# A six-stage decoder on one core: two expert layers split over two PSUM banks, constants queued behind the input rows, and extra products in the first stages

## The chip, the cores and the metric

The kernel runs on one core of a Trainium2 chip. The metric is the device time of one launch in microseconds (us), taken as the median of several runs. Besides the timed runs there is one profiled execution, from which the page and the trace come.

## The reference

For each of 16 independent batches of 128 tokens by 128 features, six blocks are applied, each followed by a residual sum and a layer norm. Cut to what matters:

```python
x = _layernorm(x + _L0_attn_ref(x, ...))          # 16 heads of 8, relu weights
x = _layernorm(x + _L0_xattn_ref(ctx, x, ...))    # queries from x, keys and values from 77 context rows
x = _layernorm(x + _L0_ffn_ref(x, ...))           # 16 experts, each picks 32 tokens
x = _layernorm(x + _L1_attn_ref(x, ...))          # decay mixing, then a gated MLP
x = _layernorm(x + _L1_xattn_ref(x, ctx, ctx, ...))
x = _layernorm(x + _L1_ffn_ref(x, L1_ffn_weight)) # ternary weights

# the expert block (_L0_ffn_ref): for each expert e its 32 chosen tokens tok
h = relu(tok @ w1[e] + b1[e])
h = relu(h @ w2[e] + b2[e])
y = (h @ w3[e] + b3[e]) * gate    # added back at the chosen tokens
```

Everything is in float32.

## The kernel before

The 16 batches share four slots (`SLOTS = 4`): batch b uses the buffers of slot b % 4. Each slot owns one PSUM tensor `ps{s}` of 128 rows by 1024 columns, which is two banks of 512 columns (`BANK = 512`). A batch is a sequence of phases on each of four engines: TensorE (PE, 69 phases), VectorE (DVE), ScalarE (ACT) and GpSimd (POOL). Each phase is a piece of a Python generator between two `yield`s. The order in which the phases of different batches stand on an engine is written out by hand, one hexadecimal digit a phase, in `ORDERS`; the change leaves it as it is. Each phase waits for marks of other engines (`ready(...)` on PE, `act.wait_ge(*mark(...))` on ACT) and ends with a mark of its own (`did(...)`), counted in one semaphore for each engine and slot. An engine works off its instructions in order, so a phase that waits holds up all that is behind it on that engine.

**The beginning.** SP issues the loads of the first four batches' rows (`load(b, b)`, L284), then five large pieces of the weights (L295). ACT issues a small load of the identity and `pick` (L406), the first weights `qkv1` (L408), and the rest of the constants, 920.5 KB (L409, semaphore `const_loaded`). PE runs two products on zeros (`WARM = 2`, L893), then, in the order 0, 1, 3, 2, transposes the rows of the four batches as they come (`x1_turned`, helper at L845). ACT copies them out (`x1t_ready`, helper `move`, L420) in the order 0, 3, 2, 1. PE then runs the query, key and value products (L911 to L913) for batches 1, 0, 3, 2. Batch 0 adds seven transposes of constant rows, for which PE waits for `const_loaded`. Then come the attention scores of the first block (`group_scores`, L860), each half of which ACT (L420) and DVE (L647) carry from PSUM to SBUF, and the weighted sums (`narrow_sums`, L870). POOL waits for `const_loaded` before its first phase (L360), and DVE before the masking of the queries (`q1_apart`, L643).

**The expert layers.** A layer is 16 products of 32 rows by 128 columns, four of them side by side in one group g (L1066). All four groups write into the second bank. When the layer is done (`e1_done` to `e3_done`), ACT adds the bias and clips, in four operations of 128 columns (L497), and signals once. PE transposes the four groups into the first bank (`turn_four`, L845), and ACT copies them out as one operation of 512 columns (L420). After the third layer the four groups are summed into 128 columns with the gated choice matrix (L1097, `y3_ready`). "moe1" and "moe2" are the transposes after the first and the second layer.

Of the kernel before, what the change touches and what calls it, by code (L numbers as in the profile page):

```python
# [34 lines left out]
BANK = 512  # L35
# [21 lines left out]
def offsets(parts):  # L57
    at, out = 0, {}
    for name, n in parts:
# [58 lines left out]
             "h5t_ready tanh_u x5t_ready q5t_ready m5t_ready p5_ready0 p5_ready1 o5_moved o5t_ready x6t_ready").split(),  # L118
# [11 lines left out]
             "x6_turned y6_ready").split(),  # L130
# [4 lines left out]
def decoder(nc, rows_in, weights, const, out):  # L135
# [3 lines left out]
    with held:  # L139
# [90 lines left out]

        def thirds(t, rows=128):
            return t[0:rows, :].rearrange("p (q e c) -> p q e c", q=H // 2, e=3)
# [49 lines left out]
        def _(sp):  # L282
            def load(b, s):
                sp.dma_start(inputs[s][:, :], rows_in[bass.ds(b, 1), :, :].rearrange("b p n -> (b p) n")).then_inc(sem(f"x_loaded{s}"), 16)  # L284
# [5 lines left out]
            for b in range(1, SLOTS):  # L290
                load(b, b)
            at = WEIGHT_AT[PIECES[0]][1]
# [111 lines left out]
        def _(act):  # L404
# [4 lines left out]
            act.dma_start(cst[:, first:CONST_COLS], const[:, first:CONST_COLS]).then_inc(sem("const_loaded"), 16)  # L409
# [64 lines left out]
            def q2(b, s):  # L474
# [17 lines left out]
                for layer in range(3):  # L492
                    func, last = (ACT.Identity, "e3_moved") if layer == 2 else (ACT.Relu, f"e{layer + 1}_relu")
                    act.wait_ge(*mark(f"e{layer + 1}_done", b))
                    for g in range(4):
                        cols = slice(BANK + g * D, BANK + (g + 1) * D)
                        r = act.activation(prob[s][:, cols], p[:, cols], func, bias=bias[layer][:, g:g + 1])  # L497
                    r.then_inc(*did(last, b))
                    yield
                    if layer < 2:  # L500
                        move(prob[s][:, 0:BANK], p[:, 0:BANK], f"moe{layer + 1}_turned", b, f"moe{layer + 1}t_ready")
                        yield
# [338 lines left out]
        def _(pe):  # L841
            mm = pe.matmul

            def turn(out_, src):
                return pe.transpose(out_, src, row("ident", src.shape[0])[:, 0:src.shape[0]])  # L845
# [56 lines left out]
            def q0(b, s):  # L902
                p = ps[s]
                pe.wait_ge(sem(f"x_loaded{s}"), loads(b, s))
                turn(p[:, 0:D], xin[s][:, :]).then_inc(*did("x1_turned", b))
                yield
# [132 lines left out]
            def q2(b, s):  # L1039
# [21 lines left out]
                def layer(k):  # L1061

                    for g in range(4):
                        for j in range(4):
                            e = 4 * g + j
                            r = mm(p[32 * j:32 * j + 32, BANK + g * D:BANK + (g + 1) * D], prob[s][:, e * TOPK:(e + 1) * TOPK], weight(f"exp{k}", e * D, (e + 1) * D), start=True, stop=True)  # L1066
                    r.then_inc(*did(f"e{k}_done", b))
# [21 lines left out]
                ready("e2_relu", b)  # L1089
                turn_four(prob[s][:, BANK:2 * BANK]).then_inc(*did("moe2_turned", b))  # L1090
# [4 lines left out]
                ready("e3_moved", b)  # L1095
                for g in range(4):
                    r = mm(p[:, 0:D], prob[s][:, 3 * BANK + g * S:3 * BANK + (g + 1) * S], prob[s][:, BANK + g * D:BANK + (g + 1) * D], start=(g == 0), stop=(g == 3))  # L1097
# [176 lines left out]
```

## Time and profile before

| | |
|---|---|
| median of 3 runs | 722.18 us (720.54 to 726.77) |
| profiled execution, its own time | 726.24 us |
| its span, first to last instruction | 724.4 us (1.8 us lie outside) |
| PE busy | 681.0 us, 94% |
| DVE busy | 533.2 us, 74% |
| ACT busy | 336.4 us, 46% |
| POOL busy | 181.1 us, 25% |
| mean granted TensorE clock | 0.971 |

PE busy is the time with a product under way, PEld the time of loading stationary operands, which overlaps it. A busy PE need not be at its peak. The granted clock is 1.00 for 2.4 GHz and 0.50 for 1.2 GHz. In the profile each float32 product shows as two instructions (LDWEIGHTS and MATMUL twice), a transpose as one.

### The profile page before, as it was taken

The numbers are of one execution on the slowest core, as the hardware profiler recorded it, in microseconds if no ns is written. First come the engines' busy times: TensorE is split into PE (matmuls) and PEld (weight loads), VectorE is DVE, ScalarE is ACT, GpSimd is POOL, SyncE is SP. The second block draws the span as 40 slices with busy tenths as digits, with TensorE's granted clock in tenths as the row PEclk, the third lists the DMA queues.
The fourth block names the chain that finished last, engine by engine and source line by source line (L and its number), as shares of the span: only waits on it lengthen the run. The fifth ranks groups of instructions, "written<-read, shape, count | busy, mean of one in ns | idle before, by whom it ended". The sixth has DMA issues, their size and how long they took to land.

```text
span 724.4 us, 25651 instructions
## 1 busy us (share of the span) xinstructions
PE 681.0 (94%) x10942; PEld 522.1 (72%) x10942; DVE 533.2 (74%) x1872; ACT 336.4 (46%) x912; POOL 181.1 (25%) x530
## 2 busy tenths in 40 slices
PE   6999988999899999899999999999999999989996
PEld 4478866777567788677767788777776778776774
DVE  1584898777567869987677877987767786897753
ACT  1454545533354554553454455454345455445332
POOL 6040011233133201222342301222323320122222
PEclk7799999999999999999999999999999999999995
DMA  9400000000000000000000000000000000000000
GB/s 351 154 11 3 3 2 2 3 2 6 10 16 14 11 2 3 2 3 2 6 13 21 13 3 2 3 2 2 6 2 10 7 2 3 2 2 2 3 1 16
DMA packets 6129, 13.01 MB, mean 18 GB/s; under 512 B 768, under 2 KB 5248, under 8 KB 5376
## 3 DMA queue, kind: packets, MB, share of 16 engines
q1 hardware_dynamic: 5584, 10.17, 3.9%
q8 instruction: 86, 1.41, 0.8%
q10 hardware_dynamic: 432, 1.21, 0.5%
q14 instruction: 27, 0.22, 0.1%
HBM read 10.33 MB, written 1.05 MB: 16 GB/s over the span
## 4 chain that ended last, share of the span: by engine, by line
PE 58%; DVE 29%; POOL 5%; issue 4%; ACT 3%; DMA 1%; SPq 0%; POOLq 0%; DVEq 0%
PE ps L860 7%; PE ps L845 7%; PE ps L1152 4%; PE ps L979 4%; PE ps L870 3%; PE ps L1066 3%; PE ps L1186 3%; DVE big L734 2%; PE ps L1033 2%; PE ps L1009 2%; DVE stats L594 2%; POOL rstd L345 2%; PE ps L994 2%; PE ps L1020 2%; DVE top L733 2%
## 5 line engine op out<-in xcount | busy, mean ns | idle before, releaser
L420 ACT ACTIVATE prob<-ps 128x512 f32<-128x512 f32 (+1 forms) x160 | 121.6, 766 | 122.0 <-PE ps L887 59.4
L344 POOL TENSOR_SCALAR veps<-mv 128x1 f32<-128x1 f32 (+1 forms) x112 | 22.3, 199 | 430.9 <-DVE mv L595 386.6
L420 ACT ACTIVATE xt<-ps 128x128 f32<-128x128 f32 x128 | 34.4, 277 | 87.7 <-PE ps L845 82.1
L497 ACT ACTIVATE prob<-ps,bias 128x128 f32<-128x128 f32 x192 | 54.1, 371 | 37.3 <-PE ps L1066 37.1
L345 POOL TENSOR_TENSOR rstd<-veps,half_exp 128x1 f32<-128x1 f32 (+1 forms) x112 | 63.6, 568 | 9.3
L621 DVE TENSOR_REDUCE neg_max<-ps 128x8 f32<-128x616 f32 x64 | 50.6, 791 | 9.9 <-PE ps L860 5.0
L1066 PE MATMUL ps<-wts,prob 128*32 128x128 f32 x1536 | 52.2, 280 | 2.2 <-ACT prob L420 2.1
L420 ACT ACTIVATE big<-ps 128x256 f32<-128x256 f32 (+2 forms) x64 | 25.5, 410 | 57.8 <-PE ps L870 29.8
L1066 PEld LDWEIGHTS ps<-wts,prob 128*32 128x32 f32 x1536 | 40.5, 112 | 10.6 <-ACT prob L420 6.5
L860 PE MATMUL ps<-kt 32*128 32x512 f32 x128 | 37.1, 712 | 2.8 <-DVE prob L647 1.4
L600 DVE TENSOR_SCALAR xs<-zz,mv,rstd 128x128 f32<-128x128 f32 x80 | 28.8, 361 | 13.7 <-POOL rstd L345 10.7
L1020 PE MATMUL ps<-v,prob 77*64 77x65 f32 x1024 | 36.7, 225 | 1.7 <-DVE big L699 1.5
L870 PE MATMUL ps<-prob,v 77*32 77x128 f32 (+1 forms) x1024 | 37.6, 283 | 0.5 <-DVE prob L647 0.2
L1020 PEld LDWEIGHTS ps<-v,prob 77*64 77x64 f32 x1024 | 32.4, 137 | 7.1 <-DVE big L699 3.4
L1152 PE MATMUL ps<-xt,wts 128*128 128x128 f32 x256 | 34.5, 288 | 1.3 <-ACT xt L420 1.1
L1186 PE MATMUL ps<-kt,own_k 32*77 32x128 f32 x512 | 34.9, 275 | 0.8 <-ACT nmt L420 0.4
L1009 PE MATMUL ps<-big,kt 64*77 64x128 f32 x512 | 35.2, 276 | 0.4
L1152 PEld LDWEIGHTS ps<-xt,wts 128*128 128x128 f32 x256 | 31.7, 200 | 3.9 <-ACT xt L420 3.1
L1033 PE MATMUL ps<-wts,prob 128*128 128x128 f32 x256 | 33.2, 280 | 1.3 <-DVE prob L703 1.3
L870 PEld LDWEIGHTS ps<-prob,v 77*32 77x32 f32 (+1 forms) x1024 | 27.0, 112 | 9.9 <-issue 3.8
L647 DVE TENSOR_SCALAR prob<-ps 128x512 f32<-128x512 f32 x32 | 21.7, 684 | 15.7 <-PE ps L860 15.5
L979 PE MATMUL ps<-xt,wts 128*128 128x128 f32 x256 | 33.1, 278 | 0.0
(200 smaller groups left out, 1595.5 us busy)
## 6 DMA issues: line engine op xcount, KB each, us to landing
inputs<-rows_in SPq DMA_DIRECT2D x16, 132.0 KB, 2.2
wts<-weights SPq DMA_DIRECT2D x1, 2048.0 KB, 16.9
wts<-weights SPq DMA_DIRECT2D x1, 1408.0 KB, 19.7
wts<-weights SPq DMA_DIRECT2D x1, 1216.0 KB, 9.9
wts<-weights SPq DMA_DIRECT2D x1, 1032.0 KB, 13.7
wts<-weights SPq DMA_DIRECT2D x1, 1024.0 KB, 11.9
decoded<-res SPq DMA_DIRECT2D x16, 64.0 KB, 1.5
cst<-const ACTq DMA_DIRECT2D x1, 920.5 KB, 7.9
```

Source lines behind the costliest of these rows:

```text
L345: pool.tensor_tensor(out=rstd[s][0:rows, k:k + 1], in0=veps[s][0:rows, :], in1=half_exp[0:rows, :], op=ALU.pow).then_inc(*did(f"rstd_{name ...
L420: act.activation(dst, src, func, **kw).then_inc(*did(signal, b))
L497: r = act.activation(prob[s][:, cols], p[:, cols], func, bias=bias[layer][:, g:g + 1])
L621: return v.tensor_reduce(neg_max[s][:, 8 * half:8 * half + 8].rearrange("p (a h) -> p a h", a=2), sc, AX.X, ALU.max, negate=True)
L845: return pe.transpose(out_, src, row("ident", src.shape[0])[:, 0:src.shape[0]])
L860: r = mm(p[:, j * BANK:j * BANK + 4 * n], still[s][at, :], own[s][at, :], start=True, stop=True)
L870: r = mm(p[32 * j:32 * j + 32, tile * S:(tile + 1) * S], values[s][0:rows, v0:v0 + 32], prob[s][0:rows, at:at + S], start=(second == 0), s ...
L979: r = mm(p[:, k * S:(k + 1) * S], weight("q2", k * 128, (k + 1) * 128), xt[s][:, :], start=True, stop=True)
L1020: r = mm(p[c:c + HALF_COLS, o0:o0 + 65], prob[s][0:C, i * S + c:i * S + c + HALF_COLS], v65[s][:, h * 65:(h + 1) * 65], start=True, stop=True)
L1066: r = mm(p[32 * j:32 * j + 32, BANK + g * D:BANK + (g + 1) * D], prob[s][:, e * TOPK:(e + 1) * TOPK], weight(f"exp{k}", e * D, (e + 1) * D ...
L1152: r = mm(p[:, k * S:(k + 1) * S], weight("up4", k * 128, (k + 1) * 128), xt[s][:, :], start=True, stop=True)
L1186: mm(p[0:C, c0:c0 + S], own_k5[s][at, g * C:(g + 1) * C], q5t[s][at, :], start=(g == 0), stop=False, skip_group_check=True)
```

## The change

Four edits are made, and nothing else:

- The rest of the constants is loaded by SP, behind the four row loads and ahead of the weight pieces, and no longer by ACT.
- For each of the first four batches PE computes, after the transpose of the rows, two products of the identity with itself, 128 by 128 in float32, into the second bank. Nobody reads them.
- The second and third expert layer write groups 0 and 1 into the first 256 columns of the first bank, and groups 2 and 3 into those of the second (`expert_rows`). PE signals after group 1 (`e2_first`, `e3_first`) and after group 3. ACT clips groups 0 and 1 after the first signal and signals itself (`e2_half`, `e3_half`); then it waits for the second signal and clips the others. The transposes after the second layer go to the last 256 columns of each bank, and ACT copies them out as one operation over both banks.
- PE waits for each half on its own: before the transposes of groups 0 and 2 after the second layer, and before groups 0 and 2 of the final sum.

The diff, without the lists of mark names, into which `e2_half`, `e3_half`, `e2_first` and `e3_first` are put:

```diff
+        def expert_rows(p, layer, g):
+            at = BANK + g * D if layer == 0 else g // 2 * BANK + g % 2 * D
+            return p[:, at:at + D]
...
             for b in range(1, SLOTS):
                 load(b, b)
+            first = CONST_AT["pick"][1]
+            sp.dma_start(cst[:, first:CONST_COLS], const[:, first:CONST_COLS]).then_inc(sem("const_loaded"), 16)
             at = WEIGHT_AT[PIECES[0]][1]
             for k, name in enumerate(PIECES[1:]):
...
             act.dma_start(wts[:, at], weights[:, at]).then_inc(sem("w_loaded0"), 16)
-            act.dma_start(cst[:, first:CONST_COLS], const[:, first:CONST_COLS]).then_inc(sem("const_loaded"), 16)
             act.wait_ge(sem("ident_loaded"), 16)
...
                 for layer in range(3):
                     func, last = (ACT.Identity, "e3_moved") if layer == 2 else (ACT.Relu, f"e{layer + 1}_relu")
-                    act.wait_ge(*mark(f"e{layer + 1}_done", b))
                     for g in range(4):
-                        cols = slice(BANK + g * D, BANK + (g + 1) * D)
-                        r = act.activation(prob[s][:, cols], p[:, cols], func, bias=bias[layer][:, g:g + 1])
+                        if layer > 0 and g == 0:
+                            act.wait_ge(*mark(f"e{layer + 1}_first", b))
+                        if g == (0 if layer == 0 else 2):
+                            act.wait_ge(*mark(f"e{layer + 1}_done", b))
+                        r = act.activation(prob[s][:, BANK + g * D:BANK + (g + 1) * D], expert_rows(p, layer, g), func, bias=bias[layer][:, g:g + 1])
+                        if layer > 0 and g == 1:
+                            r.then_inc(*did(f"e{layer + 1}_half", b))
                     r.then_inc(*did(last, b))
                     yield
                     if layer < 2:
-                        move(prob[s][:, 0:BANK], p[:, 0:BANK], f"moe{layer + 1}_turned", b, f"moe{layer + 1}t_ready")
+                        dst, turned = prob[s][:, 0:BANK], p[:, 0:BANK]
+                        if layer == 1:
+                            dst, turned = dst.rearrange("p (a c) -> p a c", a=2), p[:, :].rearrange("p (a c) -> p a c", a=2)[:, :, 2 * D:BANK]
+                        move(dst, turned, f"moe{layer + 1}_turned", b, f"moe{layer + 1}t_ready")
...
                 turn(p[:, 0:D], xin[s][:, :]).then_inc(*did("x1_turned", b))
+                if b < SLOTS:
+                    for k in range(2):
+                        mm(p[:, BANK:BANK + S], row("ident"), row("ident"), start=True, stop=True)
                 yield
...
-                            r = mm(p[32 * j:32 * j + 32, BANK + g * D:BANK + (g + 1) * D], prob[s][:, e * TOPK:(e + 1) * TOPK], weight(f"exp{k}", e * D, (e + 1) * D), start=True, stop=True)
+                            r = mm(expert_rows(p, k - 1, g)[32 * j:32 * j + 32, :], prob[s][:, e * TOPK:(e + 1) * TOPK], weight(f"exp{k}", e * D, (e + 1) * D), start=True, stop=True)
+                        if k > 1 and g == 1:
+                            r.then_inc(*did(f"e{k}_first", b))
...
-                ready("e2_relu", b)
-                turn_four(prob[s][:, BANK:2 * BANK]).then_inc(*did("moe2_turned", b))
+                for g in range(4):
+                    if g % 2 == 0:
+                        ready("e2_half" if g == 0 else "e2_relu", b)
+                    at = g // 2 * BANK + 2 * D + g % 2 * D
+                    r = turn(p[:, at:at + D], prob[s][:, BANK + g * D:BANK + (g + 1) * D])
+                r.then_inc(*did("moe2_turned", b))
...
-                ready("e3_moved", b)
+                ready("e3_half", b)
                 for g in range(4):
+                    if g == 2:
+                        ready("e3_moved", b)
                     r = mm(p[:, 0:D], prob[s][:, 3 * BANK + g * S:3 * BANK + (g + 1) * S], prob[s][:, BANK + g * D:BANK + (g + 1) * D], start=(g == 0), stop=(g == 3))
```

## Rows read from the trace of the kernel before

**Rows 1.** The page: engines' busy time, then TensorE clock in 40 slices
```profile
PE 681.0 (94%) x10942; PEld 522.1 (72%) x10942; DVE 533.2 (74%) x1872; ACT 336.4 (46%) x912; POOL 181.1 (25%) x530
...
PEclk7799999999999999999999999999999999999995
```
**Rows 2.** Busy time by stretch: length, five engines, granted clock, DMA share, GB/s
```profile
5.00:10.00 5.00, 0.75 (x4) 0.35 (x3) 0.20 (x1) 0.28 (x1) 2.19 (x39) 0.93 1.00 389
10.00:15.00 5.00, 4.37 (x22) 3.76 (x22) 1.99 (x8) 1.19 (x7) 3.26 (x10) 0.50 1.03 435
...
20.00:25.00 5.00, 4.32 (x28) 2.17 (x32) 3.84 (x9) 2.08 (x7) 0.00 (x0) 0.50 0.71 300
...
80.00:120.00 40.00, 34.44 (x520) 27.88 (x516) 36.22 (x130) 19.96 (x64) 5.12 (x12) 0.96 0.01 2
```
**Rows 3.** The same view in half microseconds, where the clock changes
```profile
9.00:9.50 0.50, 0.00 (x0) 0.00 (x0) 0.00 (x0) 0.00 (x0) 0.00 (x0) 0.84 0.93 391
...
26.00:26.50 0.50, 0.50 (x6) 0.11 (x2) 0.00 (x0) 0.00 (x0) 0.00 (x0) 0.59 0.00 0
```
**Rows 4.** Start in order of time: start, length, engine, line, what [idle before]
```profile
1.29 3.78 PE L893 MATMUL ps<-prob 128*128 128x512 f32 x4 [1.29 <-POOL prob L323]
...
4.87 0.63 PE L845 MATMUL ps<-cst,inputs 128*128 128x128 f32 x2
...
9.65 0.46 POOL L360 TENSOR_TENSOR xbias<-inputs,cst 128x128 f32<-128x128 f32 x1 [2.81 <-issue]
...
9.75 0.69 PE L845 MATMUL ps<-cst,inputs 128*128 128x128 f32 x2 [4.25 <-DMA inputs<-rows_in]
```
**Rows 5.** The chain that ended last, first 30 us: start, length, what
```profile
2.09 7.61 DMA inputs<-rows_in
...
11.06 0.77 PE ps L911 x2
11.83 0.43 PE ps L912 x2
...
17.66 2.03 PE ps L860 x4
...
28.59 0.79 PE ps L870 x24
```
**Rows 6.** PE in order of time at clock 1.00
```profile
205.14 1.13 PE L860 MATMUL ps<-kt 32*128 32x512 f32 x4
...
206.63 1.06 PE L979 MATMUL ps<-xt,wts 128*128 128x128 f32 x8
```
**Rows 7.** Durations in ns (min/median/max) of L893 and of L911 in 0:30
```profile
L893 PE MATMUL ps<-prob x4: 1061/1061/1220, 1.3 to 4.0; 128*128 128x512 f32 x4
...
L911 PE MATMUL ps<-xt,wts x8: 421/421/582, 11.1 to 16.4; 128*128 128x128 f32 x8
```
**Rows 8.** DMAs in 5:6 us: queue (q1 is SP's, q10 ACT's), packets, MB, share
```profile
q10 hardware_dynamic: 46, 0.34, 92.7%
q1 hardware_dynamic: 35, 0.03, 9.8%
```
**Rows 9.** DMA issues of the whole run: what, count, KB each, median us to landing
```profile
inputs<-rows_in SPq DMA_DIRECT2D x16, 132.0 KB, 2.2
```
**Rows 10.** Who waited for whom on PE and PEld: us in total, times, longest
```profile
PE ps L1066 <- ACT prob L420: 2.1, 4, 0.7
PE ps L845 <- ACT prob L497: 1.9, 3, 1.4
...
PE ps L1097 <- ACT prob L497: 0.4, 1, 0.4
...
PEld ps L845 <- issue: 10.3, 39, 0.8
```
**Rows 11.** One third expert layer in order of time (batch 0)
```profile
106.89 1.08 PE L1066 MATMUL ps<-wts,prob 128*32 128x128 f32 x32
...
108.04 1.14 ACT L497 ACTIVATE prob<-ps,bias 128x128 f32<-128x128 f32 x4 [1.20 <-PE ps L1066]
```

More of the change, by code:

```diff
@@ L116 @@
              "h2t_ready q2t_act m2t_ready p2_ready0 p2_ready1 o2t_act x3t_ready x2_high lg_exp xg_ready e1_relu "
[1 row of a table removed]
-             "h5t_ready tanh_u x5t_ready q5t_ready m5t_ready p5_ready0 p5_ready1 o5_moved o5t_ready x6t_ready").split(),
[2 rows of a table added]
+             "o5t_ready x6t_ready").split(),
     "dve": ("var_ctx cn_ready q1_apart p1_dve0 p1_dve1 o1_normed v5_ready var_y1 var_z1 h2_ready q2t_dve "
@@ L126 @@
              "s2t_ready1 o2_ready0 o2_ready1 o2_turned y2_ready x3_turned lg_ready chosen_turned gathered "
[3 rows of a table removed]
-             "x6_turned y6_ready").split(),
[3 rows of a table added]
+             "o5_turned y5_ready x6_turned y6_ready").split(),
 }
```

9 rows, old and new, of the table MARKS are left out of this document.

## The prediction

> **What bounds the kernel now.** I read the page first. PE is busy 681.0 us of 724.4 [rows 1], so only 43 us can be won by closing gaps on it, unless its work itself becomes faster. The clock line beside it shows where that is possible: two slices of 18 us at 7 tenths, then 9 or more nearly to the end. The busy times by stretch put figures on this: in the stretches from 10 to 15 and from 20 to 25 us the granted clock is 0.50, the lower level of 1.2 GHz, though PE is busy 4.3 and 4.4 us of 5 [rows 2]. It falls between 9.0 and 9.5 us and comes back between 26.0 and 26.5 us [rows 3]. Before the fall PE had stood idle for 4.25 us, waiting for the rows of batch 3 [rows 4]. I don't take the 1.00 of the first 9 us at face value: an instruction of L893 streams 512 columns in 1061 ns [rows 7], while four such instructions of L860, two and two side by side, end within 1.13 us later on [rows 6] and within 2.03 at clock 0.50 [rows 5]. So PE starts at the lower level as well. That a fall is recorded at 9.0 says that the higher level had been granted in between, while PE idled and could use nothing of it.
>
> The second view is the chain that ended last. It begins with a DMA: the row load issued at 2.09 us lands 7.61 us later [rows 5], where the row loads of the whole run take 2.2 us in the median [rows 9]. Until it lands PE, ACT and DVE all stand. After that the chain is PE's almost without a break up to 28.59 us, where the weighted sums begin in earnest [rows 5].
>
> Third, the stages of the expert block. In 80 to 120 us PE has 5.6 us of idle time, but DVE is busy 36.2 of 40 us there [rows 2]: this stretch is held by DVE (the choice of tokens), and a quicker layer gives back only what PE or DVE waits for in it.
>
> **The constants behind the rows.** While both queues run, ACT's moves 0.34 MB in 46 packets in the sixth microsecond and SP's 0.03 MB in 35 packets [rows 8]: 7.4 KB a packet against 0.9 KB. The rows of batches 2 and 3 starve behind the constants. After the change the constants stand behind them on the same queue, and only the identity and the first weights (528 columns of 4 bytes on 128 rows, 264 KB) share the engines with four times 132 KB of rows [rows 9]. I take the landing of batch 3's rows as 2.09 + 2.2 + some 0.7 = 5.0 us, in place of 9.70. The 0.7 is my allowance, near the lone load's 2.2 and far from 7.6, because 2 us of transfers stand ahead of it instead of 5. The constants then land at 5.0 + 0.92 MB at the 389 GB/s of 5 to 10 us [rows 2] = 7.4 us, with some tail 8; now they are there at 9.65, where POOL starts [rows 4]. They are wanted by batch 0's constant transposes at about 8.3, so they no longer set anything. ACT loses one issue, which it spends before it has work. The weights are pushed back by 0.45 us of SP's issue time and the 920.5 KB that no longer run beside them; the total is the same, and the earliest piece is wanted only at the first weighted sum, behind which I see 16 us of PE work.
>
> The Trainium skill, "DMA: Bandwidth & Descriptors", section "Issuing engines are not separate DMA queues", speaks against this edit: DMAs of several engines run on the same 16 DMA engines and interleave, and the choice of the issuer is worth only its issue time. By it the rows would land at 9.7 as before. Its section on queues and rings says that an engine takes turns between queues packet by packet, and with that the sixth microsecond agrees. What the first reading would give is the second rival.
>
> **The identity products.** They add 8 products (16 instructions) and remove nothing. At the low level a product of two instructions takes 0.43 us in a row of such (L912 [rows 5]), at the high level four take 1.0 us (L979 [rows 6]), so 0.25. Eight cost 3.4 us or 2.0 us. PE ends its products on zeros at 5.07 (1.29 + 3.78 [rows 4]). With four transposes at 0.15 to 0.2, PE comes to the first query product (L911) at 5.07 + 0.6 + 2.0 = 7.7 us if the clock rises at about 5, or at 5.07 + 0.8 + 3.4 = 9.3 us if it does not, against 11.06 now [rows 5]. The last ACT copy before it, under 0.3 us, is covered by batch 2's own pair of products. So even in the dear case they fit into the time that the rows set free; without that cover they would cost their 3.4 us.
>
> What they bring is the clock. PE is then busy without a gap from 1.29 us on, and the 4.25 us of idle time ahead of the fall are gone. If the clock stays at 1.00, the work from 11.06 to 28.59 shrinks:
> - 12 query, key and value products at 0.43 become 0.25 each: 2.2 us, and 0.2 for the constant transposes;
> - the scores: a group of four instructions takes 2.03 us at the low level [rows 5] and 1.13 at the high one, of which some 0.1 overlaps what follows [rows 6]. The first group gives 1.0, the overlapping pair behind it 1.0, the stretch of 24.5 to 26.4 another 0.9;
> - the first weighted sum gives 0.4.
>
> Together 5.7 us. With 11.06 - 7.7 = 3.4 us for the earlier start that is 9.1. I take off 1.1, because DVE is busy 3.84 us of 5 from 20 us on [rows 2], and when PE runs twice as fast its 0.7 us per half of scores comes to lie on the path. **Gain at the start: 8.0 us**, bounds 1.8 (start at 9.3, clock unchanged) and 9.5. Orders are fixed and nothing later has a date of its own but the weights, so what is won at 28 us is kept to the end.
>
> **The expert layers by halves.** No work is added: the same products, clips and transposes, with two signals and two waits more on PE and as many on ACT for each batch. The latency shrinks: now the clip starts when all 1.08 us of a layer are done and takes 1.14 us (106.89, 108.04 [rows 11]); with halves the first 0.6 us of clip lie beside the second half of the layer, so the chain is 0.5 us shorter, and the transposes of the first half, 0.3 us, lie beside the second clip. This pays only where PE waits for it. In the list of waits L497 ends 1.9 us of PE's idle time before transposes and 0.4 before the last sum [rows 10], but 1.4 of the 1.9 are a single wait, which by the order of the phases stands after batch 1's first layer, and that stays as it is. That leaves 0.9, and a part of the 2.1 us before L1066 that wait for the copy behind it. **Gain 1.0 us**, bounds +2.5 and a loss. The loss would come from PE's sequencer: the trace has no wait between two transposes of one group, and the nearest row is PEld's idle time before transposes for which nothing else is named, 10.3 us in 39 times or 0.26 us each [rows 10]. I take zero, since PE's instructions are queued ahead and waits that are already met show no gap in the dense stretches; 32 added waits at 0.26 would be 8.4 us. ACT's clips in two pairs take 0.1 us more a layer, on an engine that is busy 46%.
>
> **Sum.** 8.0 + 1.0 = 9.0 us. From the profiled execution, 726.24 - 9.0 = 717.2 us; that execution is 4.1 us above the median of the runs, by more than anything I can assign to a row, so I set the difference against the median: 722.18 - 9.0 = **713.2 us**. A measurement of this kernel tells a change of 1%, 7.2 us, from none.
>
> **Rivals.**
> 1. *The clock does not hold.* For: in 10 to 15 us PE was busy nine tenths of the time with just such products, and the clock stayed at 0.50 [rows 2]. Against: products of this size run at 1.00 everywhere later. It would rise and fall as before, only about 2 us earlier, and the gain is 11.06 - 9.3 = 1.8 us plus 1.0: 719.4 us. If it holds for a part of the stretch, the time lies between this and the forecast.
> 2. *The rows land as late as before.* The moved load doesn't do what it says: the rows wait for other transfers (the first weights, the large pieces queued on SP). Then batch 3's and 2's transposes start at 9.75 with a pair of products at 0.43 each between them, and the first query product goes from 11.06 to about 11.9. With the 1.0 of the halves: 722.0 us. Against it: the packets of [rows 8].
> 3. *Slower, by the added waits.* Place: PE's sequencer at the transposes after the second layer and at the final sum. Price: 0.26 us each, 8.4 us in all, and the 1.0 of the halves gone. It decides the sign from 8.0 / 32 = 0.25 us a wait on, if the start gives 8.0; if the start gives only 1.8, the time is 722.2 + 8.4 - 1.8 = 728.8 us.
> 4. *More than that.* In 80 to 120 us the clock is 0.96 on average, so it is at the low level for some 3 us there [rows 2], and the mean of 0.971 over the whole span means 42 us at the low level, 17 of them at the start and 25 later. Each costs half its length where PE is dense. If the shorter waits take 10 of those 25 away, the time is 713.2 - 5 = 708 us.
>
> **How the numbers follow.** Chances: forecast 0.55, with its own range of 709 to 717; rival 1 0.25; rival 2 0.10; rival 3 0.04; rival 4 0.06. The range that should hold 8 in 10 goes from 708 to 721: it takes in the forecast, rival 4's edge and most of rival 1. A gain of over 7.2 us comes with some four fifths of the forecast's cases and with rival 4: 0.44 + 0.06 = 0.50. Rivals 1 and 2, the rest of the forecast and half of rival 3 are within 1%: 0.48. Slower: 0.02.
>
> **What the profile after would show.** Right: batch 3's transpose at 5 to 6 us; POOL's first sum at 7.5 to 8.5; L911 at 7.5 to 8.5 with its median well under 421 ns; a granted clock of 1.00 in 10 to 25 us; the first large run of L870 at about 20.5 us instead of 28.59; the first clip of layers 2 and 3 starting 0.5 us before the layer ends. Wrong: a fall of the clock in the first 25 us, rows of batch 3 after 8 us, idle time of PE put down to "issue" before L845 well over 10.3 us in total. The forecast fails above all if the clock at the start depends on something other than the gap I see before its fall.

## The result, and the profile after

The changed kernel takes **719.59 us** in the median of 20 runs (715.77 to 727.35). The kernel before, run again beside it, takes 725.7 us (20 runs, 720.54 to 729.31, and a single one of them 827.62). The ratio is **0.993, with the interval 0.991 to 0.995**: faster by 0.7%, or some 5 us. The forecast was a gain of 9.0 us. Set against the three runs known then (722.18) it gave 713.2 us, and by that number the measured gain is only 2.6 us; against the new 725.7 it would have given 716.7, and the measured gain is some 55% of the forecast one. The time lies in the range and in the case "within 1%". Here and below, ratios and mean differences leave out single runs that lie over 1.5% above the fastest of their kernel, which are 5 of the 80 runs of the kernels with the new start and the halves, none of the 55 with the new start alone, and two of the kernel before.

The start did nearly what the prediction wrote. The timeline of the changed kernel's start (start and busy time in us, then engine, line, operation and tiles):

```profile
4.87 0.42 PE L858 MATMUL ps<-cst,inputs 128*128 128x128 f32 x1
5.08 1.06 PE L921 MATMUL ps<-cst 128*128 128x128 f32 x4
5.41 0.29 DVE L607 BATCH_NORM_STATS2 stats<-inputs 77x6 f32<-77x128 f32 x1 [1.48 <-DMA inputs<-rows_in]
...
8.19 0.46 PE L927 MATMUL ps<-xt,wts 128*128 128x128 f32 x2 [0.18 <-ACT xt L426]
8.45 0.46 POOL L367 TENSOR_TENSOR xbias<-inputs,cst 128x128 f32<-128x128 f32 x1 [1.61 <-issue]
...
19.47 2.68 PE L883 MATMUL ps<-prob,v 128*32 128x128 f32 x80
```

PE no longer stands still for 4.25 us before a transpose [rows 4]; L921 (the identity products) follows the transposes at once. The first query product, L911 before and L927 now, starts at 8.19 us instead of 11.06 [rows 5]. POOL's first sum, which needs the constants, starts at 8.45. The load of the constants is now SP's (the page's list of DMA issues; the last number is us from issue to landing):

```profile
cst<-const SPq DMA_DIRECT2D x1, 920.5 KB, 5.8
```

The chain of the changed kernel has the large run of weighted sums (L883, before L870) at 19.54 us, where it stood at 28.59 [rows 5]; in the timelines the first instruction of the run starts at 19.47 and, before, at 28.52:

```profile
11.82 1.08 PE ps L873 x4
19.54 0.79 PE ps L883 x24
```

A group of four score instructions (L873, before L860) now takes 1.08 us instead of 2.03. The windows of the changed kernel, the same stretches as in [rows 2] and then two near the end (columns: length, busy time of PE, PEld, DVE, ACT, POOL, granted clock, DMA share, GB/s):

```profile
5.00:10.00 5.00, 4.82 (x38) 4.54 (x36) 0.82 (x4) 1.45 (x6) 3.22 (x42) 1.00 1.00 403
10.00:15.00 5.00, 4.11 (x27) 2.54 (x28) 3.64 (x11) 1.18 (x5) 4.67 (x16) 1.00 1.04 439
20.00:25.00 5.00, 4.92 (x90) 3.52 (x82) 2.50 (x8) 2.41 (x10) 0.00 (x0) 1.00 0.64 266
80.00:120.00 40.00, 33.98 (x515) 26.36 (x515) 35.60 (x138) 19.56 (x60) 6.69 (x17) 0.96 0.01 2
690.00:700.00 10.00, 9.87 (x115) 8.03 (x111) 3.10 (x9) 3.62 (x7) 1.67 (x4) 0.63 0.01 2
700.00:710.00 10.00, 8.13 (x69) 5.99 (x68) 3.68 (x15) 2.27 (x5) 1.68 (x5) 0.50 0.02 7
```

The clock is 1.00 in all three stretches of the start, and the instructions bear it out: L927 has a median of 275 ns in the first 30 us, where L911 had 421 [rows 7]. In the last two windows it is 0.63 and 0.50. The same two windows of the kernel before:

```profile
690.00:700.00 10.00, 9.32 (x119) 6.66 (x119) 5.37 (x15) 4.70 (x11) 1.79 (x5) 1.00 0.01 2
700.00:710.00 10.00, 8.76 (x140) 7.17 (x137) 3.20 (x9) 4.39 (x8) 1.71 (x4) 0.95 0.01 2
```

This is where the first loss shows. Two operations of DVE mark how far the work has come, the output norm of batch 3 and that of batch 11. Before:

```profile
226.56 0.47 DVE L600 TENSOR_SCALAR res<-zz,mv,rstd 128x128 f32<-128x128 f32 x1 [0.28 <-POOL rstd L345]
...
569.13 0.48 DVE L600 TENSOR_SCALAR res<-zz,mv,rstd 128x128 f32<-128x128 f32 x1
```

and after:

```profile
216.85 0.47 DVE L613 TENSOR_SCALAR res<-zz,mv,rstd 128x128 f32<-128x128 f32 x1 [0.28 <-POOL rstd L352]
...
559.03 0.48 DVE L613 TENSOR_SCALAR res<-zz,mv,rstd 128x128 f32<-128x128 f32 x1
```

The lead is 9.05 us at the weighted sums, 9.7 at batch 3 and 10.1 at batch 11. At the end it is 724.4 - 717.3 = 7.1 us. The loss lies behind batch 11, and what differs there is the clock: it fell at 692 us and stayed low to the end (25 us), where before it fell at 709 (15 us).

So a pair of profiles tells of a lead of 10 that shrinks to 7, and 20 runs of each kernel of one of 5. Two theories went to the chip:

- **Theory A.** The gain at the start is real, but the stretches at the lower clock, at the start and elsewhere, differ from run to run whatever the kernel. One profile prices them wrongly.
- **Theory B.** The old start always costs what the profile shows, and the change itself gives part of the gain back later (by its added waits, or by falls of the clock that it brings on).

### The profile page after: what moved, and what is told of

It is laid out like the page before. It is cut to its first block, busy times and chain, and to the rows that moved or that the text cites. A ratio compares the mean times of both kernels' runs of the same rounds, so it can differ in the third digit from the quotient of the medians.

```text
span 717.3 us, 25683 instructions
## 1 busy us (share of the span) xinstructions
PE 679.1 (95%) x10958; PEld 524.1 (73%) x10958; DVE 532.4 (74%) x1872; ACT 337.5 (47%) x912; POOL 181.6 (25%) x530
## 4 chain that ended last, share of the span: by engine, by line
PE 58%; DVE 30%; POOL 5%; issue 4%; ACT 2%; POOLq 0%; DVEq 0%
PE ps L858 7%; PE ps L873 7%; PE ps L1176 4%; PE ps L883 4%; PE ps L995 4%; PE ps L1210 3%; PE ps L1082 3%; DVE big L747 2%; PE ps L1049 2%; PE ps L1025 2%; DVE stats L607 2%; POOL rstd L352 2%; PE ps L1010 2%; PE ps L1036 2%; DVE top L746 2%
## 5 line engine op out<-in xcount | busy, mean ns | idle before, releaser
L505 ACT ACTIVATE prob<-ps,bias 128x128 f32<-128x128 f32 x192 | 54.6, 370 | 27.3 <-PE ps L1082 27.3
L883 PE MATMUL ps<-prob,v 77*32 77x128 f32 (+1 forms) x1024 | 37.5, 285 | 0.5 <-DVE prob L660 0.2
L1210 PE MATMUL ps<-kt,own_k 32*77 32x128 f32 x512 | 37.3, 287 | 0.5 <-ACT nmt L426 0.4
L873 PE MATMUL ps<-kt 32*128 32x512 f32 x128 | 34.4, 637 | 2.8 <-DVE prob L660 1.4
L1176 PE MATMUL ps<-xt,wts 128*128 128x128 f32 x256 | 34.5, 288 | 1.3 <-ACT xt L426 1.1
L1210 PEld LDWEIGHTS ps<-kt,own_k 32*77 32x77 f32 x512 | 29.9, 150 | 6.4 <-ACT nmt L426 2.5
L900 PE MATMUL ps<-nmt,pick_r 64*77 64x128 f32 (+1 forms) x512 | 33.9, 251 | 0.0
L883 PEld LDWEIGHTS ps<-prob,v 77*32 77x32 f32 (+1 forms) x1024 | 27.1, 113 | 9.0 <-ACT prob L426 3.7
## 6 DMA issues: line engine op xcount, KB each, us to landing
wts<-weights SPq DMA_DIRECT2D x1, 1024.0 KB, 10.2
```

The lines of the kernel that those rows point to most:

```text
L505: r = act.activation(prob[s][:, BANK + g * D:BANK + (g + 1) * D], expert_rows(p, layer, g), func, bias=bias[layer][:, g:g + 1])
L873: r = mm(p[:, j * BANK:j * BANK + 4 * n], still[s][at, :], own[s][at, :], start=True, stop=True)
L883: r = mm(p[32 * j:32 * j + 32, tile * S:(tile + 1) * S], values[s][0:rows, v0:v0 + 32], prob[s][0:rows, at:at + S], start=(second == 0), s ...
L1176: r = mm(p[:, k * S:(k + 1) * S], weight("up4", k * 128, (k + 1) * 128), xt[s][:, :], start=True, stop=True)
L1210: mm(p[0:C, c0:c0 + S], own_k5[s][at, g * C:(g + 1) * C], q5t[s][at, :], start=(g == 0), stop=False, skip_group_check=True)
```

## The experiments

All ran beside the kernel before, on the same chip. "Mean difference" is the mean of a kernel's runs less the mean of the runs of the kernel before beside it, pooled where a kernel ran more than once; the error behind it is one standard error. In the profiles I read three marks (all from the timeline): the start of the first large run of weighted sums (S), the output norm of batch 3 (b3) and that of batch 11 (b11).

**The kernel before, once more and three more times.** No edit.

> The kernel before, unchanged, to see how its granted clock varies from run to run. Theory A (the price of the cold start varies): the runs' mean clock spreads from about 0.97 to over 0.98, the fastest runs near 720 us are those with the highest clock, and where the profiled start is warm before 26 us the first large run of L870 comes well before 28.6 us. Theory B (the start is always cold and the gain is given back late): L870 x24 at 28.6 us and a clock of 0.50 from about 9.3 to 26 us in this profile too, and all runs have a clock of at most 0.975.

Measured: 725.49 us, ratio 1.002 (0.999 to 1.005). The profiled run took 727.8 us, with S at 29.02. Against Theory B, the single runs of the kernel before have mean clocks of up to 0.989. It was profiled three times more:

> The kernel before, one more profile. All profiled starts so far (two of this kernel, one of the halves alone, which has the same start) were cold for 17 to 24 us, and their times lie above the median. Theory A says that the unprofiled fast runs (720 to 721 us with a total of 21 to 26 us at the low level) have a start that is warm sooner; if this profile falls on one, L870 x24 comes at 23 to 25 us and batch 3's output norm at 220 to 222 us instead of 226.6, with a time of 720 to 722 us. Theory B: cold again, 226.5.

> The kernel before, a fourth profile. Where it falls on a run of 720 to 722 us, theory A expects batch 3's output norm at 223 us or earlier; where it falls on one of 726 or more, at 226 us, or a fall of the clock in the stages behind it. Theory B (always cold for 17 us) expects 226.5 whatever the time, and is already hurt by the third profile's 223.15.

> The kernel before, a fifth profile, with the same expectations as the fourth: theory A an output norm of batch 3 at 223 us or earlier if the run takes 720 to 722 us, theory B 226.5 whatever the time.

Their profiled runs took 726.09, 725.51 and 727.02 us, with S at 26.78, 29.12 and 28.49. In all of them PE is at the lower level for some 14 to 24 us from 8 to 9 us on, but not by the same amount. In the one of 726.09 us the clock came back for part of the stretch from 15 to 20 us:

```profile
10.00:15.00 5.00, 4.37 (x22) 4.00 (x22) 2.02 (x8) 1.45 (x8) 3.08 (x10) 0.50 1.02 428
15.00:20.00 5.00, 4.11 (x18) 2.89 (x18) 1.29 (x5) 0.76 (x2) 4.07 (x14) 0.68 1.03 438
```

and its batch 3 ended 3.4 us sooner than in the first profile (226.56):

```profile
223.15 0.47 DVE L600 TENSOR_SCALAR res<-zz,mv,rstd 128x128 f32<-128x128 f32 x1 [0.28 <-POOL rstd L345]
```

Yet it fell again at 335, 506 and 704 us, and its time is the same 726. This bears out A in that the falls differ between executions, and B so far as no profiled start of the old kernel was warm.

**The constants behind the rows, alone.**

```diff
+            first = CONST_AT["pick"][1]
+            sp.dma_start(cst[:, first:CONST_COLS], const[:, first:CONST_COLS]).then_inc(sem("const_loaded"), 16)
-            act.dma_start(cst[:, first:CONST_COLS], const[:, first:CONST_COLS]).then_inc(sem("const_loaded"), 16)
```

> Only the constants move behind the rows. Rows of batch 3 at about 5.4 us as in the full change, POOL's first sum at about 8.4. PE then idles from about 6 us until the first copies are out, under 1 us, and L911 begins at about 6.5 us. Theory 1 (the rows alone keep the clock): clock 1.00 in 10 to 25 us and the whole start gain, 8 to 9 us. Theory 2 (the products are needed): the clock stays at or falls to 0.50, L911 at 421 ns, gain of the start 3 to 5 us.

> Only the constants, again, beside the full change on one chip. If the identity products and the halves are worth what the traces of the start say (batch 3's output norm 0.5 to 2.5 us earlier), this is 1 to 3 us slower than the full change. If they are given back, it is the same or faster.

Measured: 718.59 us, ratio 0.990 (0.986 to 0.994), and 721.34 us, ratio 0.993 (0.990 to 0.996); mean difference -5.6 +- 0.6 us. This one edit has the whole effect. The rows alone bring the query products of the first run to 6.82 us, 4.2 us earlier than before and earlier than in the full change, since no identity products stand ahead of them. S comes at 22.86:

```profile
6.82 0.77 PE L912 MATMUL ps<-xt,wts 128*128 128x128 f32 x2 [0.63 <-ACT xt L421]
...
22.86 2.68 PE L871 MATMUL ps<-prob,v 128*32 128x128 f32 x80
```

In the second run S comes as early as with everything:

```profile
8.56 0.63 PE L913 MATMUL ps<-xt,wts 128*128 128x128 f32 x2
...
10.71 0.39 PE L913 MATMUL ps<-xt,wts 128*128 128x128 f32 x2
...
19.63 2.68 PE L871 MATMUL ps<-prob,v 128*32 128x128 f32 x80
```

Neither start is at the higher level from the beginning, though the clock reads 1.00 until its first recorded fall. The two instructions of a product take 0.63 us together up to 9.2 us in the second run and up to 13 us in the first, and 0.39 behind the rise. The first run has the same 22 instructions of PE in its window from 10 to 15 us as the kernel before had at 0.50 [rows 2]:

```profile
10.00:15.00 5.00, 4.93 (x22) 3.60 (x21) 1.63 (x7) 0.53 (x4) 4.67 (x16) 1.00 1.01 424
```

The clock rose at about 14 us there and fell once more at 17.7 for 3.4 us; in the second run it rose at about 10. In the full change the rise came at 6.4 us, among the identity products. So the recorded clock can't be read ahead of its first change, and a mean clock that is worked out from it misses such a stretch.

**The identity products, alone.**

```diff
+                if b < SLOTS:
+                    for k in range(2):
+                        mm(p[:, BANK:BANK + S], row("ident"), row("ident"), start=True, stop=True)
```

> Only the eight identity products. The rows of batch 3 still land at about 9.7 us, so PE idles some 3 us before it. Theory 1 (the gap decides over the clock): a fall as before, and the pair of products between the last two transposes is added at 0.43 us each: 0.8 us slower at L911, no gain. Theory 2: the gap is now short enough that no fall comes, and L870 x24 comes at about 23 us, gain 5 us.

Measured: 722.19 us, ratio 0.996 (0.993 to 0.999), mean difference -3.1 +- 0.8. The rows still land late (PE stands for 2.95 us before the transpose), but the recorded clock is now low for two stretches of 3.4 us at 10 and 20 us only, and S is at 25.20:

```profile
9.83 0.47 PE L845 MATMUL ps<-cst,inputs 128*128 128x128 f32 x1 [2.95 <-DMA inputs<-rows_in]
```

```profile
10.00:15.00 5.00, 5.00 (x32) 4.83 (x33) 1.91 (x7) 1.37 (x7) 3.29 (x10) 0.68 1.01 426
```

So filling PE's gap acts through the clock without any earlier data. The same can be had without new code:

```diff
-WARM = 2
+WARM = 4
```

> The kernel before with four products on zeros instead of two, so that PE is busy until about 8.9 us and the rows still land at 9.3 to 9.8. It isolates the clock from the rows. Theory A: no fall at the start in the profile, L911 at about 11 us, L870 x24 at about 23 us; the median gains what a cold start costs times how often it comes, 2 to 4 us, less than the 5.7 of the profiled execution. Theory B: the start is always cold in the kernel before, and the median gains the whole 5.7 us.

Measured: 720.81 us, ratio 0.997 (0.994 to 0.999), mean difference -3.2 +- 0.6, S at 23.46. A fall of 3.4 us still came at 10.6 us, and of the 5 us won at S the time keeps some 3. Two more products on zeros, eight instructions in all, fill PE up to 7.9 us:

```profile
1.29 6.60 PE L893 MATMUL ps<-prob 128*128 128x512 f32 x8 [1.29 <-POOL prob L323]
```

**The halves, alone.** Kernel after without the first and the third diff:

```diff
-            sp.dma_start(cst[:, first:CONST_COLS], const[:, first:CONST_COLS]).then_inc(sem("const_loaded"), 16)
+            act.dma_start(cst[:, first:CONST_COLS], const[:, first:CONST_COLS]).then_inc(sem("const_loaded"), 16)
-                if b < SLOTS:
-                    for k in range(2):
-                        mm(p[:, BANK:BANK + S], row("ident"), row("ident"), start=True, stop=True)
```

> Only the split expert layers. By the prediction 1.0 us faster, 0 to 2.5, with the start as before. If instead the added waits cost PE, slower by up to 8 us and idle time of PE before transposes put down to issue well above 10.3 us.

Measured: 724.5 us, ratio 0.9999 (0.997 to 1.003), mean difference -0.3 +- 0.8. Its profile has the same start as that of the unchanged kernel beside it (S at 28.92 and 29.02, both low from 8 us for 23.9 us), so the two can be laid side by side: it leads by 0.1 us at S, 0.2 at b3 and 0.6 at b11, so it wins 0.5 us by then. More profiles, below, give 0.3 to 0.5 us for the stretch from b3 to b11 alone, which is half of the batches.

**The full change, twice more.** No edit to the kernel after.

> The changed kernel once more, beside the others on one chip. Theory A (its own start is the same in every run, what varies lies behind it; the start of the kernel before varies): L870's counterpart x24 again at 19.5 us, and the time rises with the run's total at the low level, by about 0.4 us for each us. Theory B (the gain is given back late because of the change itself): the fall in the last stage comes at about 692 us again, 25 us ahead of the end.

> The full change, a third time. Ratio to before 0.993 to 0.995. Its start is not the same in every run, as the second profile showed (a fall at 14 us for 6.8 us): batch 3's output norm between 216.8 and 219.

Measured: 719.83 us, ratio 0.995 (0.992 to 0.999), and 721.34 us, ratio 0.995 (0.991 to 0.998). Pooled with the first result: -4.1 +- 0.6 us (42 runs). The new start isn't always warm: in the first of these the clock fell at 14 us for 6.8 us, in the second at 15 us for 3.4, and S is at 22.16 and 21.16 instead of 19.47. Windows of the first:

```profile
10.00:15.00 5.00, 3.34 (x20) 1.73 (x20) 3.32 (x9) 0.74 (x2) 4.58 (x14) 0.97 1.02 433
15.00:20.00 5.00, 5.00 (x32) 2.04 (x32) 3.19 (x7) 1.98 (x7) 2.35 (x9) 0.50 1.01 430
...
140.00:152.00 12.00, 11.74 (x170) 8.09 (x169) 9.46 (x37) 3.75 (x11) 3.31 (x8) 1.00 0.01 3
```

The second has a fall of 10.2 us more at 141 us, and batch 3 ends 6.2 us later than in the first profile of the same kernel:

```profile
140.00:152.00 12.00, 11.91 (x118) 8.28 (x117) 6.82 (x30) 1.79 (x7) 2.23 (x6) 0.58 0.01 1
```

```profile
223.05 0.47 DVE L613 TENSOR_SCALAR res<-zz,mv,rstd 128x128 f32<-128x128 f32 x1 [0.27 <-POOL rstd L352]
```

Its profiled run took 725.3 us, the other one 718.14: the same instructions, and more between them than between the kernels. The 10.2 us at 141 us account for most of it: from S to b3 the first takes 196.7 us and the second 201.9.

**Constants and identity products, no halves.** The first and the third diff on the kernel before.

> The full change without the split expert layers. If the halves are worth what the checkpoints of their lone run showed, 0.2 to 0.6 us, this kernel lies within 1 us of the full change in time, and its checkpoints (output norms of batches 0 to 11) lie 0.2 to 0.6 us behind those of the full change. If they are worth the 1.0 of the prediction, 1.0 us behind.

Measured: 719.9 us, ratio 0.995 (0.992 to 0.998), mean difference -4.4 +- 0.6, S at 20.11. The identity products, worth 3.1 us alone, add nothing that shows to the moved constants (-5.6 +- 0.6).

**Products against the late fall.** The full change and one identity product more behind each of four transposes of the last four batches:

```diff
+                if b >= B - SLOTS:
+                    mm(p[:, BANK:BANK + S], row("ident"), row("ident"), start=True, stop=True)
```

> The full change with one more product of the identity after each of four transposes (h5, o5, x5, x6) of the last four batches, 16 products, up to 4 us of PE. If gaps of PE in the last stage decide over the fall there, the clock holds until after 705 us and the median falls by 2 to 4 us below the full change. If not, the time is 1 to 4 us longer.

Measured: 719.74 us, ratio 0.993 (0.989 to 0.997), mean difference -5.3 +- 1.1, runs from 714.35 to 730.19. The late fall came at 703 us in its profile instead of 692 to 698, but 10.2 us were lost at 140 us. The difference to the full change (-1.2 us) is within the errors, and with the two slowest runs counted in it is gone (-3.8 +- 1.4 against -3.8 +- 0.6): not settled, and the 2 to 4 us expected were not seen.

**Constants and one more product on zeros.** The constants' diff and `WARM = 3`, three times:

```diff
-WARM = 2
+WARM = 3
```

> The constants behind the rows and three products on zeros instead of two, no identity products, no halves. PE is busy without a gap from 1.3 us to the query products, as in the full change, for 1.6 us more of products instead of eight at 0.25 to 0.43. If an unbroken PE is what matters, the start is as in the full change (L870's first large run at 19 to 22 us) and the time within 1 us of it. If not, the start is that of the constants alone (22.9 us) and another 1 us later.

> The constants and three products on zeros, again, to see whether its 0.9896 stands. If it does, the identity products are the part of the change that brings nothing over one more product on zeros, or costs: ratio 0.988 to 0.992. If it was chance, 0.993 to 0.996 as for the full change.

> The constants and three products on zeros, a third time, beside the same kernel with the halves. Ratio 0.989 to 0.993, mean time at the low level per run near 28 us.

Measured: 717.47, 718.17 and 719.78 us, ratios 0.990 (0.986 to 0.993), 0.992 (0.988 to 0.995) and 0.992 (0.989 to 0.995); pooled -6.1 +- 0.5 us in 24 runs. It is faster than the kernel before in all three, and by the pooled means (-6.1 against -4.1 for the full change, and beside it on one chip 717.47 against 721.34 us, the first from six runs) faster than the change too, with two edits instead of four. It was expected within 1 us of the full change and came out below that. In the first of its profiles PE is busy from 1.29 us with six instructions on zeros, the clock holds, and S comes at 19.23:

```profile
1.29 5.49 PE L894 MATMUL ps<-prob 128*128 128x512 f32 x6 [1.29 <-POOL prob L325]
...
19.23 2.68 PE L871 MATMUL ps<-prob,v 128*32 128x128 f32 x80
```

```profile
10.00:15.00 5.00, 4.12 (x25) 2.32 (x24) 3.85 (x11) 1.42 (x5) 4.67 (x16) 1.00 1.02 430
```

In the other two the clock fell at 14 and 16 us and S was at 21.86 and 21.73.

**The same with the halves,** twice, each beside its counterpart without them: the last kernel and all of the change's edits to the second and third expert layer.

> The same with the split expert layers. By the checkpoints of the lone halves 0.2 to 0.6 us faster than without them, which the times can hardly tell: ratio 0.987 to 0.992.

> The same with the split expert layers, a second time. Theory H0 (the halves are neutral, the first pair differed by chance): within 1 us of the kernel without them and the same time at the low level. Theory H1 (the halves bring the clock down more often): again 2 to 3 us slower than without them, with some 6 us more at the low level per run.

Measured: 721.31 us, ratio 0.997 (0.994 to 1.000), and 720.97 us, ratio 0.994 (0.990 to 0.997); pooled -3.8 +- 0.7. The first lies outside what was expected of it (0.987 to 0.992). By means on one chip the halves cost 2.6 and 1.2 us, and in a third pair (the full change against constants and identity products) 0.7: together +1.5 +- 0.6 us. Their profile in the second run has the fall at 141 us again.

## Why the prediction was right and wrong

Right, by its own steps:

| step | predicted | measured in the profile after |
|---|---|---|
| rows of batch 3 land | 5.0 us | DVE starts on them at 5.41 |
| batch 3's transpose | 5 to 6 us | 6.74, behind four identity products |
| constants land | 7.4 to 8 | 2.57 + 5.8 = 8.4 |
| POOL's first sum | 7.5 to 8.5 | 8.45 |
| first query product | 7.7 | 8.19; ACT's last copy holds it, which was put at nothing |
| its median | well under 421 ns | 275 ns |
| clock from 10 to 25 us | 1.00 | 1.00 |
| large run of weighted sums | 20.5 | 19.47 |
| gain there | 8.0 | 9.05; in the mean of profiles 8.0 |

The last line of it is from six profiles with the old start (S 28.48 in the mean, the halves alone counted in) and five with the new one (S 20.52; the full change three times, without the halves, and with the late products). **The term of 8.0 us was sized right.** In part by luck: in the first pair of profiles the earlier start gave 2.9 us of the 3.4 forecast, and the faster work 6.2 us, against 5.7 less the 1.1 taken off for DVE.

**Wrong was the step "what is won at 28 us is kept to the end".** The same two groups of profiles show it melt: 8.0 us at S, 226.1 - 219.6 = 6.5 at b3, 568.2 - 561.5 = 6.7 at b11, 724.5 - 719.3 = 5.2 at the end. It goes at two places, and at both of them the clock differs: in front of b3 (above all the 10.2 us at 140 us in two of the new group) and behind 690 us. Outside the start, PE is at the lower level for about 23 us in the old group and about 33 in the new one.

If the twelve profiles with the new start are parted by the halves, it melts in one part only. The lead over the six old starts is, in us:

| profiles with the new start | S | b3 | b11 | end |
|---|---|---|---|---|
| six without the halves | 7.6 | 7.8 | 7.5 | 7.0 |
| six with the halves | 7.6 | 5.7 | 6.3 | 5.0 |

The single runs say the same: of 80 runs with the new start and the halves 19 took over 724 us, of 55 with the new start and no halves none did, and on each of the four chips that ran both kinds only the halves had such runs. Each of the 19 has 40 us or more at the lower level by its mean clock, of the 55 only one has. **So the second step that failed is the halves' term: 1.0 us to be won, and 1.5 +- 0.6 us lost in the three pairs.**

That the clock takes it is worked out from its price and was not shown by a run that prevents the falls. The stretch from b3 to b11 gives the price: 340.5 to 341.3 us where no fall lies in it, and on average 1.4 to 1.6 us more for each fall of 3.4 us, somewhat under half its length. Over the 20 runs of the changed kernel, where the mean clock c of a run gives its low time as (1 - c) x 2 x span, the time rises by 0.39 us for each us: 22.9 us of it go with 715.8 to 717.5 us, 46.3 with 724.4 to 725.7, and 49.3 with 727.35. The spread of these runs is the clock's. The prediction's fourth rival had this quantity (25 us of low time outside the start), but only as something that could shrink. It grew.

**Behind it stands that a gain was priced from one execution.** The old start was low in all profiles, though for 14 to 24 us, and the new one, once up, is warm in some and low for 3.4 to 10.2 us in others. That is the first rival in part ("if it holds for a part of the stretch, the time lies between"); it costs about 2 us at S where it happens. Moreover, the five profiled executions of the kernel before took 726.5 us in the mean, and all its runs but the one of 827.62 took 725.0 (159 runs), so 1.5 us of every lead above come from the executions that happened to be profiled. The numbers then nearly close: 7.0 - 1.5 = 5.5 us without the halves, measured 4.4 to 6.1, and 5.6 - 1.5 = 4.1 with them, measured 4.1.

Whether some runs of the kernel before have a cheaper start than any profile shows, the mean clock can't tell. 29 of its runs have a mean clock of 0.982 or more, which is 26 us or less of recorded low time, and they took from 718.6 to 727.4 us. At the upper end of these a start at the lower level that was never recorded is likely, as in the profiles of the moved constants alone; no profile fell on such a run.

**The halves: right as work, wrong in sum.** Predicted 1.0 us, bounds +2.5 and a loss. From b3 to b11 the profiles with the halves take 340.6 us in the mean where no fall lies in the stretch, and those without 340.9; with one fall it is 342.0 against 342.5. That is 0.3 to 0.5 us in eight of the sixteen batches, and 0.7 to 0.9 in all as an estimate. The list of waits, before in [rows 10] and below of the kernel after, has what was sought on ACT's side, which waits less for the layers (27.3 us in 30 times; before it was 37.1 in 32). PE's idle time before transposes with nothing named for it is 11.8 us in 42 times against 10.3 in 39, so the third rival's 8.4 us are not there:

```profile
ACT prob L505 <- PE ps L1082: 27.3, 30, 2.4
...
PEld ps L858 <- issue: 11.8, 42, 0.8
```

The clip does start by halves, the first at 108.03 and the second at 108.88 us (in a stretch at the lower level):

```profile
106.88 2.89 PE L1082 MATMUL ps<-wts,prob 128*32 128x128 f32 x64
...
108.03 0.63 ACT L505 ACTIVATE prob<-ps,bias 128x128 f32<-128x128 f32 x2 [0.45 <-PE ps L1082]
108.88 0.63 ACT L505 ACTIVATE prob<-ps,bias 128x128 f32<-128x128 f32 x2 [0.23 <-PE ps L1082]
```

Why they bring more time at the lower level is not shown. The fall of 10.2 us at 141 us stands in 3 of 6 profiles with new start and halves and in none of the six without the halves; and by mean clocks the runs of constants, zeros and halves spend 34.0 us at the lower level, against 28.6 without the halves. An experiment that fills PE there, behind the expert stage of batch 3, was not made.

**The rivals.** That 719.59 us lies next to the first rival's 719.4 is chance: its sum was a start at 9.3 us with the clock as before, and the profile has neither. The second (rows as late as before) fell: the moved constants alone are worth 5.6 us. The Trainium skill, "DMA: Bandwidth & Descriptors", section "Issuing engines are not separate DMA queues", says that several issuing engines save only the time of issuing; it can't be carried over to which load lands first, as the prediction's second rival did. In the constants-only kernel the issuer, the place behind the rows and the moment of issue (2.57 us instead of 1.63) differ, and the measured ratios are 0.990 and 0.993. Which of the three does it was not parted: no run has the constants on ACT's queue at the later moment. What the section "Queues, rings and completion order" of the same page says (turns by packet) agrees with the 7.4 KB against 0.9 KB a packet [rows 8]. The third (added waits) fell as a mechanism on the sequencer; that the halves lose is right, but by another way. The theories: **A stands for which falls come and how long they are. B is right in so far as the halves carry a loss** once the start is repaired, and wrong for the rest of the change, whose lead goes from 7.6 to 7.0 us in the profiles.

What stays open: what the halves change for the clock, and what sets off the fall at 141 us; why the last fall comes sooner or later behind b11 (133 to 140 us, in either kernel); how cold the old start is in unprofiled runs.

## What to carry to other kernels

If a kernel's clock falls at several places, take several profiles before pricing a stretch at the lower level, read the level ahead of the first recorded fall from the instructions' own times, and carry each gain through marks in the middle and at the end of the trace; a gain that comes from the clock may be lost again to the clock later. Put a large load that nobody needs yet behind the small ones that start the work, on the same queue, and fill TensorE's wait for the first data with products on zeros; here these two edits alone gave 0.990 to 0.992. A finer split of a step that waits little is worth measuring on top of the other edits, and not only alone, since alone it showed nothing and in their company it cost more than its gain; look at the slow end of the runs too, where its loss lay.

## What was unexpected of the hardware

- TensorE stayed at 0.50 for up to 24 us at the start though it was busy 4 us and more of every 5 [rows 2], and it kept 1.00 over the same work when the 4.25 us of idle time ahead of it were gone, though only in part of the executions: in 4 of the 12 profiles with the moved constants no fall is recorded in the first 25 us, and in the others it is one of 3.4 to 10.2 us at 14 to 18 us.
- Ahead of its first recorded fall the clock reads 1.00 whatever the level: with the constants alone products took the long 0.63 us a pair until 13 us in one execution and 9.2 in another.
- Between the start and the last one, falls are 3.4 us long but for three of 10.2 us at 140 to 142 us. They stand at few places of the work, the same in all kernels, but not at each in every execution: one begins 86.0 to 86.7 us behind S in nine of the 20 profiles. In the stretch from b3 to b11 one of 3.4 us costs 1.4 to 1.6 us.
- Every profile has a last fall, that begins between 692 and 709 us, 133 to 140 us behind b11, and lasts to the end (15 to 25 us); in the profile after PE is busy 9.87 of the 10 us in which it begins.
- Small transfers on one queue starved behind a large one on another: 132 KB of rows took 7.6 us from issue to landing beside the 920 KB [rows 5, 8], and with these behind them DVE could start on them at 5.41.
